# GpSimd's semaphores, the last quad, and identity transposes at the start of a graph layer with routed experts

## The diff under test

- GpSimd's scatters count on 4 semaphores in place of 12, its stores on 3 in place of 6. A scatter of a group now also waits for that of the group four before, and a store of a quad for that of the quad three before.
- The last quad (n = 33) is worked on with three tiles in place of four.
- VectorE makes the probabilities and biases of the last two quads between the results of the quad before, in place of after them.
- TensorE runs 8 transposes of the identity matrix before the first transposes of the adjacency, and 24 after them; they write to `ps_g`, which is not read.

```diff
--- before.py
+++ after.py
@@ -46,6 +46,8 @@
 DVE_TILES = 2
 UA, UB = 6, 6
 UR = 12
+WAYS = 4
+STORE_WAYS = 3
 EARLY_GROUPS = 22
 EARLY_QUADS = (EARLY_GROUPS * GT - E * (P - 1)) // GT
 LATE_QUADS = QUADS - EARLY_QUADS
@@ -54,6 +56,11 @@
 STORE_LAG = 4
 
 
+def tiles_of(n):
+
+    return T - 1 if isinstance(n, int) and n == QUADS - 1 else T
+
+
 class Step:
 
 
@@ -61,7 +68,10 @@
         self.n = unroll * k + c
         self.slot, self.slot2, self.slot3 = c % unroll, c % 2, c % 3
         self.nth = k + c // unroll
+        self.nth3 = k * (unroll // 3) + c // 3
         self.fixed = isinstance(k, int)
+        self.tiles = T - 1 if self.fixed and unroll == UB and self.n == QUADS - 1 else T
+        self.cols = slice(0, self.tiles * P)
 
 
 def scattered_by(c):
@@ -252,7 +262,7 @@
         place_step = sem("place_step")
         row_ok = sem("row_ok")
         numbered = sem("numbered")
-        scattered = [sem(f"scattered{s}") for s in range(UR)]
+        scattered = [sem(f"scattered{s}") for s in range(WAYS)]
         list_step = sem("list_step")
         listed = sem("listed")
         fill_ok = sem("fill_ok")
@@ -272,7 +282,7 @@
         bh_sb = sem("bh_sb")
         y_ps = sem("y_ps")
         res_ok = sem("res_ok")
-        stored = [sem(f"stored{s}") for s in range(UB)]
+        stored = [sem(f"stored{s}") for s in range(STORE_WAYS)]
 
         block = ctx.enter_context(nc.Block())
 
@@ -327,8 +337,13 @@
                 eng.dma_start(table[bass.ds(r, P)], filler[:]).then_inc(fill_in, 16)
 
         def table_written(eng, groups):
-            for s in range(UR):
-                eng.wait_ge(scattered[s], 16 * T * len(range(s, groups, UR)))
+            for s in range(WAYS):
+                eng.wait_ge(scattered[s], 16 * T * len(range(s, groups, WAYS)))
+
+        def ring_slot_free(eng, n):
+
+            if n >= UR:
+                eng.wait_ge(scattered[n % WAYS], 16 * T * ((n - UR) // WAYS + 1))
 
         def tile_start(eng, n, t):
             return eng.value_load(tile_row[t:t + 1, bass.ds(n, 1)], min_val=0, max_val=E * REGION)
@@ -385,10 +400,10 @@
                     for j in range(UB):
                         q = Step(UB, k, first + j)
                         sp.wait_ge(res_ok, T * (q.n - UB + 1))
-                        load_tiles(sp, q, range(T))
+                        load_tiles(sp, q, range(q.tiles))
                 for n in range(first + UB * trips, end):
                     sp.wait_ge(res_ok, T * (n - UB + 1))
-                    load_tiles(sp, quad(0, n), range(T))
+                    load_tiles(sp, quad(0, n), range(tiles_of(n)))
 
             load_quads(UB, EARLY_QUADS - 1)
             fill(sp, range(E))
@@ -444,7 +459,7 @@
             def number(g):
 
                 s = g.n % UR
-                pool.wait_ge(scattered[s], 16 * T * (g.n // UR))
+                ring_slot_free(pool, g.n)
                 pool.tensor_tensor(rows[:, s, :, C_TOK], rows[:, s, :, C_TOK], ring_tokens[:], ALU.add
                                    ).then_inc(numbered, 1)
 
@@ -452,10 +467,11 @@
 
                 n, t = divmod(tile, T)
                 if t == 0:
+                    after(pool, scattered[n % WAYS], 16 * T * (n // WAYS))
                     pool.wait_ge(row_ok, n + 1)
                     after(pool, numbered, n - UR + 1)
                 pool.indirect_dma_start(table, bass.IndirectOffsetOnAxis(ap=index[:, n % UR, t:t + 1], axis=0),
-                                        rows[:, n % UR, t], None).then_inc(scattered[n % UR], 16)
+                                        rows[:, n % UR, t], None).then_inc(scattered[n % WAYS], 16)
 
             for c in range(A_FIRST - 1, JOIN):
                 if g := group(0, c - 1):
@@ -476,16 +492,17 @@
                 if not q.fixed:
                     pool.wait_ge(res_ok, T * (q.n + 1))
 
+                after(pool, stored[q.slot3], 16 * T * q.nth3)
                 after(pool, paced, q.n)
                 pool.tensor_tensor(pace_out[:, q.slot:q.slot + 1], pace[:], pace[:], ALU.add).then_inc(paced, 1)
-                for t in range(T):
+                for t in range(q.tiles):
                     if q.fixed:
                         pool.wait_ge(res_ok, T * q.n + t + 1)
 
                     pool.indirect_dma_start(
                         out_rows, bass.IndirectOffsetOnAxis(ap=token[:, q.slot, t:t + 1], axis=0),
                         result[:, q.slot, t], None, bounds_check=last_token, oob_is_err=False,
-                    ).then_inc(stored[q.slot], 16)
+                    ).then_inc(stored[q.slot3], 16)
 
             for n in range(SCATTERING):
                 for tile in range(scattered_by(JOIN + n - 1), scattered_by(JOIN + n)):
@@ -500,8 +517,8 @@
             for n in range(first + UB * trips, QUADS):
                 store(quad(0, n))
 
-            for s in range(UB):
-                pool.wait_ge(stored[s], 16 * T * len(range(s, QUADS, UB)))
+            for s in range(STORE_WAYS):
+                pool.wait_ge(stored[s], 16 * sum(tiles_of(n) for n in range(s, QUADS, STORE_WAYS)))
 
         @block.tensor
         def _(pe):
@@ -586,6 +603,11 @@
                                      skip_group_check=True)
                 last.then_inc(rank_ok, 1)
 
+            def warm(n):
+
+                for i in range(n):
+                    pe.transpose(ps_g[:, 0:P], ident[:], ident[:])
+
             def body(k, c):
                 nxt, cur, one, two, three = (group(k, c + d) for d in (1, 0, -1, -2, -3))
                 if two:
@@ -594,7 +616,7 @@
                     logits(three)
                 if two:
                     hidden_chunk(two, 1)
-                if nxt:
+                if nxt and not (isinstance(k, int) and c == A_FIRST):
                     adj_transposes(nxt)
                 if isinstance(k, int) and c == 0:
                     fold_transpose()
@@ -629,9 +651,9 @@
                 if q.fixed and q.n == 0 and c < 2:
                     pe.wait_ge(h_sb, HC * GROUPS - 1 + c)
                 w = slice(c * P, (c + 1) * P)
-                pe.matmul(ps_h[c % 2][:], w1_hi[:, w], yhat_hi[:, q.slot2], start=True, stop=False)
-                pe.matmul(ps_h[c % 2][:], w1_hi[:, w], yhat_lo[:, q.slot2], start=False, stop=False)
-                pe.matmul(ps_h[c % 2][:], w1_lo[:, w], yhat_hi[:, q.slot2], start=False, stop=True
+                pe.matmul(ps_h[c % 2][:, q.cols], w1_hi[:, w], yhat_hi[:, q.slot2, q.cols], start=True, stop=False)
+                pe.matmul(ps_h[c % 2][:, q.cols], w1_hi[:, w], yhat_lo[:, q.slot2, q.cols], start=False, stop=False)
+                pe.matmul(ps_h[c % 2][:, q.cols], w1_lo[:, w], yhat_hi[:, q.slot2, q.cols], start=False, stop=True
                           ).then_inc(bh_ps, 1)
 
             def expert(q, t, col):
@@ -670,7 +692,7 @@
                     expert(prev, 2, expert_column(pe, prev, 2))
                 if cur:
                     hidden_b(cur, 3)
-                if prev:
+                if prev and prev.tiles == T:
                     expert(prev, 3, expert_column(pe, prev, 3))
 
             def join(g30, g31, q0, q1):
@@ -691,6 +713,9 @@
                 hidden_b(q0, 3)
                 ranks(g31)
 
+            warm(8)
+            adj_transposes(group(0, 0))
+            warm(24)
             phase_a(pe, body)
             pe.wait_ge(listed, 1)
             join(group(0, GROUPS - 2), group(0, GROUPS - 1), quad(0, 0), quad(0, 1))
@@ -792,12 +817,12 @@
             def yhat_copy(q):
                 act.wait_ge(yt_ps, q.n + 1)
                 after(act, bh_ps, HC * (q.n - 1))
-                act.copy(yhat_hi[:, q.slot2], ps_x[:]).then_inc(yhi_sb, 1)
+                act.copy(yhat_hi[:, q.slot2, q.cols], ps_x[:, q.cols]).then_inc(yhi_sb, 1)
 
             def gelu_b(q, c):
                 act.wait_ge(bh_ps, HC * q.n + c + 1)
                 after(act, y_ps, T * (q.n - 1))
-                act.activation(hidden_q[:, q.slot2, c], ps_h[c % 2][:], ACT.Gelu, bias=b1_col[:, c:c + 1]
+                act.activation(hidden_q[:, q.slot2, c, q.cols], ps_h[c % 2][:, q.cols], ACT.Gelu, bias=b1_col[:, c:c + 1]
                                ).then_inc(bh_sb, 1)
 
             def copy_bias(q, t):
@@ -809,7 +834,7 @@
                     ins.then_inc(bias_ok, 1)
 
             def tanh(q):
-                act.wait_ge(b_load[q.slot], 16 * T * (q.nth + 1))
+                act.wait_ge(b_load[q.slot], 16 * (T * q.nth + q.tiles))
                 after(act, prob_ok, q.n)
                 act.activation(tanh_half[:], rows_b[:, q.slot, :, C_BELOW:C_BELOW + E], ACT.Tanh, scale=0.5
                                ).then_inc(tanh_ok, 1)
@@ -947,7 +972,7 @@
 
                 if one:
                     dve.wait_ge(agg_ok, one.n + 1)
-                    after(dve, scattered[one.n % UR], 16 * T * (one.n // UR))
+                    ring_slot_free(dve, one.n)
                     dve.tensor_tensor(rows[:, one.n % UR, :, 0:D], agg[:], x_in[:, one.slot], ALU.add).then_inc(x1_ok, 1)
```

(16 more changed lines are left out.)

## What the kernel has to compute

```python
def _L0_gnn_ref(node_features, adj_matrix, W, b):
    degree = jnp.sum(adj_matrix, axis=-1)
    d_inv_sqrt = jnp.power(degree, -0.5)
    norm_adj = adj_matrix * d_inv_sqrt[:, :, None] * d_inv_sqrt[:, None, :]
    transformed = jnp.einsum('bnf,of->bno', node_features, W) + b
    return jax.nn.relu(jnp.einsum('bnm,bmo->bno', norm_adj, transformed))

def _L0_ffn_ref(x, W1, b1, Wg, bg, Wd, bd):      # HID 512, E 8
    xf = x.reshape(-1, x.shape[-1])
    H = gelu(xf @ W1 + b1)
    probs = softmax(H @ Wg + bg)
    assign = jnp.argmax(probs, axis=-1)
    for e in range(8):
        y = H @ Wd[e] + bd[e]
        out = out + jnp.where((assign == e)[:, None], probs[:, e:e + 1] * y, 0.0)
    return out.reshape(x.shape)

x = x + _L0_gnn_ref(_layernorm(x), adj, gnn_W, gnn_b)
x = x + _L0_ffn_ref(_layernorm(x), W1, b1, Wg, bg, Wd, bd)
```

## Where the time went without the edit

| what | before |
|---|---|
| time, median of 3 runs | 519.57 us (517.46 to 519.77) |
| time of the profiled execution | 519.57 us |
| its span | 517.8 us |
| PE busy | 475.3 us (92%) |
| VectorE (DVE) busy | 418.9 us (81%) |
| GpSimd (POOL) busy | 366.9 us (71%) |
| ScalarE (ACT) busy | 345.1 us (67%) |
| chain that ended last | PE 70%, DVE 14%, issue 8%, ACT 5% |

### Its profile

The page is one execution under the profiler, slowest core; times in us unless marked ns, Lnnn a source line. Parts: engine busy times, 40 slices in busy tenths (PEclk is TensorE's granted clock), DMA queues, the critical chain, the costliest instruction groups (busy, mean ns, idle before and its releaser), DMA issues.

```text
span 517.8 us, 14553 instructions
## 1 busy us (share of the span) xinstructions
PE 475.3 (92%) x3329; PEld 393.0 (76%) x3330; DVE 418.9 (81%) x1958; ACT 345.1 (67%) x724; POOL 366.9 (71%) x408
## 2 busy tenths in 40 slices
PE   1599999999999999999999999999999999999970
PEld 1577766776776776776668999999999999999960
DVE  5879999999999999998768887777777777777650
ACT  2468988888988888888776555555555555555520
POOL 3425787887888888887677777777776656665761
PEclk9979999999999999999999999999999999999995
DMA  9338342333234234201344333333333222222110
GB/s 225 92 91 249 104 121 88 99 115 112 72 109 118 67 112 121 70 29 36 72 110 101 100 88 97 97 97 96 105 108 91 84 73 79 77 81 61 42 37 0
DMA packets 68983, 48.21 MB, mean 93 GB/s; under 512 B 9011, under 2 KB 64567, under 8 KB 68928
## 3 DMA queue, kind: packets, MB, share of 16 engines
q1 hardware_dynamic: 58976, 29.73, 22.9%
q0 software_dynamic: 8448, 17.52, 9.9%
q10 hardware_dynamic: 1504, 0.35, 0.3%
HBM read 29.42 MB, written 18.66 MB: 93 GB/s over the span
## 4 chain that ended last, share of the span: by engine, by line
PE 70%; DVE 14%; issue 8%; ACT 5%; DMA 1%; POOL 1%; ACTq 0%; DVEq 0%; SPq 0%
PE ps_h L632 6%; PE ps_h L633 6%; PE ps_h L634 6%; PE ps_f L646 6%; PE ps_g L646 6%; PE ps_u L646 6%; PE ps_a L646 6%; PE ps_u L537 5%; PE ps_h L556 5%; ACT agg L743 4%; PE ps_h L557 3%; PE ps_h L558 3%; PE ps_x L621 3%; DVE bn L946 3%; PE ps_a L514 2%
## 5 line engine op out<-in xcount | busy, mean ns | idle before, releaser
L485 POOL DMA_INDIRECT out_dram<-result,token x136 | 135.6, 997 | 39.4 <-issue 32.9
L457 POOL DMA_INDIRECT table<-rows,index x128 | 131.6, 1028 | 34.9 <-issue 34.5
L800 ACT ACTIVATE hidden_q<-ps_h,b_col 128x512 f32<-128x512 f32 x136 | 93.2, 686 | 87.1 <-PE ps_h L634 87.0
L757 ACT ACTIVATE hidden<-ps_h,b_col 128x512 f32<-128x512 f32 x128 | 85.3, 698 | 9.9 <-PE ps_h L558 7.5
L556 PE MATMUL ps_h<-x2hat_hi,w_hi 128*128 128x512 f32 x128 | 59.6, 465 | 8.9 <-DVE x2hat_lo L891 5.8
L632 PE MATMUL ps_h<-yhat_hi,w_hi 128*128 128x512 f32 x136 | 64.5, 474 | 0.4 <-ACT hidden_q L800 0.3
L436 POOL TENSOR_TENSOR pow_out<-pow_in,minus_half 128x8 f32<-128x8 f32 x32 | 53.2, 1663 | 9.9 <-DVE pow_in L1007 9.9
L441 POOL TENSOR_TENSOR rows<-pow_in,minus_half 128x4 f32<-128x4 f32 x32 | 33.3, 1042 | 33.3 <-DVE pow_in L1007 33.3
L556 PEld LDWEIGHTS ps_h<-x2hat_hi,w_hi 128*128 128x128 f32 x128 | 24.6, 192 | 38.8 <-issue 35.5
L633 PE MATMUL ps_h<-yhat_lo,w_hi 128*128 128x512 f32 x136 | 53.5, 393 | 0.0
L634 PE MATMUL ps_h<-yhat_hi,w_lo 128*128 128x512 f32 x136 | 53.5, 393 | 0.0
(11 more groups left out here) (143 smaller groups left out, 1164.2 us busy)
## 6 DMA issues: line engine op xcount, KB each, us to landing
rows_b<-table SPq DMA_DIRECT2D x136, 69.5 KB
x_in<-in_x_dram SPq DMA_DIRECT2D x32, 256.0 KB, 3.1
adj_in<-in_adj_dram SPq DMA_DIRECT2D x32, 256.0 KB, 3.5
out_dram<-result,token POOLq DMA_INDIRECT x136, 2.3
wd_sb<-in_L_ffn_Wd_dram SPq DMA_DIRECT2D x4, 512.0 KB, 8.0
table<-rows,index POOLq DMA_INDIRECT x128, 2.7
table<-filler SPq DMA_DIRECT2D x9, 69.5 KB
bd_all<-in_L_ffn_bd_dram SPq DMA_DIRECT2D x1, 512.0 KB, 6.6
```

Of the source, the lines that this page charges most:

```text
L457: pool.indirect_dma_start(table, bass.IndirectOffsetOnAxis(ap=index[:, n % UR, t:t + 1], axis=0), rows[:, n % UR, t], None).then_inc(scatt ...
L485: pool.indirect_dma_start(out_rows, bass.IndirectOffsetOnAxis(ap=token[:, q.slot, t:t + 1], axis=0), result[:, q.slot, t], None, bounds_ch ...
L757: act.activation(hidden[:, c], ps_h[c % 2][:], ACT.Gelu, bias=b1_col[:, c:c + 1]).then_inc(h_sb, 1)
L800: act.activation(hidden_q[:, q.slot2, c], ps_h[c % 2][:], ACT.Gelu, bias=b1_col[:, c:c + 1]).then_inc(bh_sb, 1)
```

## Forecast, written ahead of the run

TensorE was taken as over 90% busy and unchanged in between, so only the ends counted, the last stretch being GpSimd's stores: 519.57 - 3.3 - 0.6 = 515.7 us, range 512.8 to 518.4 us.

## Timing with the edit

Run time went down by 1.0%.

| | before | after |
|---|---|---|
| median | 518.52 us (517.24 to 519.77) | 513.79 us (513.38 to 513.89) |
| the same in a second comparison, on another occasion | 518.45 us (517.12 to 520.10) | 514.46 us (513.68 to 516.09) |
| span of the profiled execution | 517.8 us | 511.9 us |

The ratio of after to before is 0.990 [0.9875, 0.9929], and 0.993 [0.9908, 0.9950] in the second comparison: 5.1 and 3.7 us less. 515.7 us was forecast.

What follows compares the result with a forecast made beforehand.

Steps and rivals of the forecast that it cites:

- 3.3 us at the end: Last stores: GpSimd's idle times of 1.39 and 0.96 us and one 1.29 us store go; 3.3 us taken.
- 0.6 us at the start: First mix and first linear layer: transposes raise TensorE's half pace; 0.6 us counted, as later steps await powers and statistics.
- 3.6 us named as the most: Kernel end: upper limit of the gain, both idle times plus one store, 1.39 + 0.96 + 1.29 us.
- TensorE did not become the limit: Kernel end: the last quad's three quarters of TensorE work was to save enough that TensorE would not limit; no separate size.
- the 1.1 us each: Start: each of two groups running at half pace would end 1.1 us sooner if the transposes raise the pace.
- The slower course that the prediction named: Start: transposes at half pace cost 1.5 us and a new clock fall 3 us, giving 520.8 us; chance of slower 0.04.
- A further fall of the clock: Part of the slower case: a new fall of TensorE's clock would cost 3 us more.
- the stretch at half clock near 26 to 33 us stays: TensorE near the start: the half-clock stretch was expected to remain, so no gain was counted for it.
- Its reason, the idle time ahead of the stretch: TensorE near the start: idle time lying ahead of the half-clock stretch was why it was expected to stay.
- The semaphores: nothing, as forecast: GpSimd's counting on fewer semaphores: added waits concern stores two or more quads old, long landed; nothing counted.

## Review

### Why the prediction was right on the time, and where a step of it missed

The time was forecast at 515.7 us (512.8 to 518.4), from 3.3 us at the end and 0.6 us at the start. The kernel took 513.79 us, and 514.46 us when measured again, both inside the range and both a little faster than said.

**Main cause: the end, 3.5 us by the profiles and 3.2 us of the timed gain.** The changed kernel without its 32 transposes took 515.19 us against 518.45, 3.2 us less (ratio 0.9939 [0.9921, 0.9958]), and an earlier comparison gave 3.0 us. In profiles, from TensorE's last expert of the fourth quad from the end to the last store it was 23.17 us before and 19.60 to 19.67 us in four executions with the new end. That is 3.5 to 3.6 us less; 3.3 us was forecast, and 3.6 us named as the most.

**The mechanism was the one forecast.** The prediction said that GpSimd's stores, 1.29 us apart, had waited 1.39 and 0.96 us for VectorE, because VectorE made probabilities and biases behind the last result, and that these waits would go, with one store more. After the change both waits are 0.16 us, which also stands there where no result is waited for. The second of them:

```profile
497.27 0.18 POOL L497 TENSOR_TENSOR pace_out<-pace 1x1 f32<-1x1 f32 x1
497.61 0.99 POOL L502 DMA_INDIRECT out_dram<-result,token  x1 [0.16 <-DVE result L1237]
```

Counted from one quad's first store to the next, the first wait gave 1.25 us and the second 0.88; the store left out gave 1.29 us. The other 0.15 us came a quad earlier, where a wait of 0.48 us fell to 0.37. With the probabilities and biases moved alone, the last store came 1.9 us sooner by the same mark; with three tiles alone, 2.3 us. Together it was 3.5 to 3.6 us, not 4.2, since each part by itself also removes the idle time of 0.96 us.

**TensorE did not become the limit, but only just.** In the row above the first store of the last quad still waited for a result of VectorE, which had waited for TensorE's expert (the chain runs through two groups of its passes, 495.03 to 497.09 us). That result ended at 497.48 us, and GpSimd had been free since 497.45.

**The start: the size was near, one step missed.** Forecast was 0.6 us from a faster first mix and linear layer, most of the 1.1 us each swallowed by the powers and statistics behind them. The transposes alone took 0.8 us off (ratio 0.9985 [0.9966, 1.0004]), and the changed kernel with and without them differed by 0.5 us, neither clear of noise. In the profiles the first mix fell from 2.05 to 1.13 us. Counted from VectorE's first instruction on the adjacency, which waits for the first load, it ended 0.8 us sooner in the changed kernel, and the first linear layer 1.2 us sooner. VectorE was indeed the limit behind them: the first transposes of x2hat, the rows for the hidden layer, started 19.6 to 19.7 us after that instruction without the transposes and 19.2 to 19.3 us with them, 0.3 to 0.5 us sooner.

The slower course that the prediction named, 24 transposes at half pace that hold up the first mix, did not come. The prediction had them end at 13.1 us (its numbers give 13.0); they took 3.05 to 4.49 us in three profiles and had ended by 11.3 us, ahead of the mix. A further fall of the clock did come in one of these profiles, from 17 to 21 us. No row bears out the 3 us that were priced for one: the first transposes of x2hat started there as early as in the other two (19.20 us, against 19.33 and 19.19).

The step that missed was that the stretch at half clock near 26 to 33 us stays. In the changed kernel's profile it ran from 22 to 29 us. The hidden chunks still began at 27.7 us but ran faster, and the first gate group behind them (the hidden layer times the router's weights) came 2.2 us sooner. The transposes are not needed for that. In the two profiled executions of the changed kernel without them, on different occasions and chips, the stretch ended at 34 us in one and at 28 us in the other, and the first gate group stood at 36.16 and 33.57 us. In the nine profiles that have such a stretch over the hidden chunks, the gate comes later the later it ends, with or without transposes: 33 us and 35.95, 32 and 35.29, 31 and 34.70 or 34.85, 30 and 34.21, 29 and 33.75, 28 and 33.39. The prediction took one execution's stretch for a property of the kernel. Its reason, the idle time ahead of the stretch, fits what was seen: with 24 transposes in that idle time instead of at the start, the clock stayed full in the profile. Yet the time fell by 0.3 us only, which is not clear of noise (ratio 0.9995 [0.9977, 1.0013]). The Trainium skill, "TensorE: Matmul & The Clock Gate", section "What's actually happening", says that the chip's activity window runs free, and that the same kernel therefore shows different numbers of slow matmuls at its start from run to run. The two executions of one program differ in the same way at a later stretch, by 2.6 us at the gate, 0.2 us of it from the first load; that the window is the cause no run here shows.

**The semaphores: nothing, as forecast.** With them alone changed, the kernel took 519.03 us against 518.77 (ratio 1.0003 [0.9976, 1.0029]). The added waits for old scatters and stores did not show. With 11 fewer semaphores the span's tail was 0.3 us shorter, and the time beyond the span 0.4 us longer (0.2 us in the changed kernel).

**The difference between 5.1 and 3.7 us** of the two comparisons of the same kernels is not clear of noise: their intervals, 3.7 to 6.5 and 2.6 to 4.8 us, overlap. The executions of the kernel before lie between 517.1 and 521.2 us, with one at 522.6. That is about as much as two things differ between profiles at the start: 2.4 us with the end of the slow stretch, and 1.26 us with the first load, which landed at 5.63 us in one execution and at 6.89 us in another of a program that is the same up to there. The clock alone does not order the timed executions: at a mean granted clock of 0.981 the spans of the kernel before are 515.4 to 517.6 us, and at 0.985 they are 516.2 to 518.3. What makes one execution slower than another stays open.

### What to carry to other kernels

Read the end of a pipeline from its last engine backwards: where that engine stands idle for another's result, look at what the other did since its previous result, and move that work into a wait it has anyway. Two cures for one wait do not add up, so price them together. Measure a change at the end from a mark close to the end: the one 470 us away moved by 0.45 us between kernels with the same end, the one 23 us away by 0.01 us. Before a stretch of half clock in a profile is counted as gain or loss of a change, look at a second execution of the same program.

### What the runs showed of the hardware

- The place of a stretch at half clock near the start is not fixed by the program: 27 to 34 us and 25 to 28 us in two executions of one kernel. It went with 2.4 us at the first gate group, counted from the landing of the first load.
- 24 transposes of 128x128 placed in TensorE's idle time at 22.9 us, ahead of that stretch, went with a clock at full through 20 to 36 us in the one execution profiled, and the mean granted clock of its ten executions was 0.987 in place of 0.983; the time hardly followed (ratio 0.9995 [0.9977, 1.0013]). Eight transposes and then 24, from 3.63 us, raised the pace ahead of the first mix at 11.96 us (1.13 us in place of 2.05 us), but the clock still fell at about 22 to 24 us in all three profiles with them, and in one also from 17 to 21 us.
- An indirect store of 128 rows of 512 bytes keeps GpSimd for 0.98 us, and where no result is waited for the next starts 1.29 us after it, with 6 semaphores for the stores or with 3.
